# Cross attention's row maxima taken bank by bank, all heads written out, and routing work moved between engines

### Which function is being tuned?

```python
# x: (1, 2048, 256), ctx: (1, 1601, 256), mask all ones
q, k, v = rope(x @ Wqkv.T)                                   # 16 heads x 16
attn = q @ k.T * SCALE + minimum(j - i, 0) * slope[h] * 8.0  # no causal mask: bias 0 above the diagonal
x = layernorm(x + softmax(attn) @ v @ proj_w.T + proj_b)
s = (x @ Wq.T) @ (ctx @ Wk.T).T / sqrt(16)                   # 16 heads, 2048 x 1601
x = layernorm(x + softmax(where(mask, s, -inf)) @ (ctx @ Wv.T) @ Wo.T)
logits = x @ router_w.T                                      # 8 experts, top 2, softmax of the two
h1 = gelu(x @ w1[e].T + b1[e])                               # 256 -> 1024, exact Gelu
x = layernorm(x + sum_over_top2(weight * (h1 @ w2[e].T + b2[e])))
```

### What does the change do?

In cross attention the ring becomes four slots of one bank each. A fill is one matmul of 402 keys and one reduction over 402, so a head has 64 fills, and four columns per query tile keep the partial maxima. The fills' place among scores and values within a key tile is now written as a string of tokens, and the order of the four query blocks within a key tile is chosen anew. Self attention keeps its ring and its sequence. All 16 heads of both attentions are written out on every engine, without a loop.

At routing VectorE builds both halves of the one-hot table `OL`, where GpSimd built the second with 16 instructions; GpSimd takes two products (`OV`) instead. ScalarE evaluates a small Gelu ahead of the first expert tile. The transposes of expert rows run two tiles ahead instead of one, SyncE issues the loads of biases two tiles behind those of weights, and in projection and norm the last groups' transposes and router matmuls are reordered. The part that splits a values batch in parts is there, but with one part. The loads and the constants are left out of the diff.

```diff
...
@@ -86,13 +85,18 @@
 
 
 
-    def __init__(self, nk, chunk, causal):
+    def __init__(self, nk, chunk, causal, single, vparts, sequences):
         self.nk = nk
+        self.single = single
+        self.beats = 1 if single else 2
+        self.slots = 4 if single else 2
+        self.vparts = vparts
+        self.sequences = sequences
         self.chunk = chunk
         self.causal = causal
         self.nu = NQB * nk
         self.nb = nk
-        self.nm = 2 * TT
+        self.nm = (4 if single else 2) * TT
         self.prologue = self.fills(0, self.nm, 1) + [("shift", 0, 0, 1, None)] + self.fills(0, self.first(LEAD), 2)
 
     def first(self, slot):
@@ -105,7 +109,13 @@
         edge = {0: "first"} if first == 0 else {}
         if end == self.nm:
             edge[len(order) - 1] = "last"
+        if self.single:
+            return [("max", n // 8 + TT // 2 * (n // 2 % 2), n // 4 % 2 * 2 + n % 2, ahead, edge.get(i)) for i, n in enumerate(order)]
         return [("max", n // 4 + TT // 2 * (n % 2), n // 2 % 2, ahead, edge.get(i)) for i, n in enumerate(order)]
+
+    def sequence(self, b):
+
+        return self.sequences[self.first((b + LEAD) % self.nb + 1) - self.first((b + LEAD) % self.nb)].split()
 
     def order(self, b):
 
@@ -113,7 +123,13 @@
         if self.causal:
             last = b // 4
             return (last, 2, 3, 1 - last) if last < 2 else (last, 0, 1, 5 - last)
-        return (2, 0, 1, 3) if self.first((b + LEAD) % self.nb) % 2 == 0 else (0, 2, 3, 1)
+        if self.first((b + LEAD) % self.nb + 1) - self.first((b + LEAD) % self.nb) == 4:
+            kinds = (1, 1, 0, 0)
+        else:
+            kinds = (1, 0, 0, 1)
+        lead = self.first((b + LEAD) % self.nb) // 2 % 2
+        free = [[0, 1], [2, 3]]
+        return tuple(free[(kind + lead) % 2].pop(0) for kind in kinds)
 
     def ring_items(self, b, h):
 
...
@@ -167,8 +182,8 @@
         return self.ring_before(before) + len(at) - at[::-1].index(True)
 
 
-SELF = Plan(TT, QB, True)
-CROSS = Plan(NXP // P, XCH, False)
+SELF = Plan(TT, QB, True, False, 1, {2: "m S0 m S1 m S2 m V0 m S3"})
+CROSS = Plan(NXP // P, XCH, False, True, 1, {4: "S0 m m S1 S2 m V0 S3 m", 5: "S0 m S1 m m S2 m S3 m V0"})
 
 
 def layer(nc, x, xT, ctxT, mask, wqkvT, wrotT, wpT, bp, slopes, xwqT, xwkT, xwvT, xwoT, rT, w1T, b1T, w2T, b2,
...
@@ -327,6 +342,7 @@
         B = [banks[:, i * QB:(i + 1) * QB] for i in range(8)]
         S = B[0:SBANKS]
         R = [banks[:, (SBANKS + 2 * i) * QB:(SBANKS + 2 * i + 2) * QB] for i in range(RSLOTS)]
+        R1 = B[SBANKS:SBANKS + 2 * RSLOTS]
         OA = B[7]
         O = B[6:8]
 
...
@@ -457,12 +474,7 @@
         def head_steps(engine, body):
 
 
-            body(0, 0, 0)
-            with engine.Fori(0, HEADS_LOOPED // RING) as it:
-                for c in range(RING):
-                    h = it * RING + (1 + c)
-                    body(h, (1 + c) % RING, it + (1 + c) // RING)
-            for h in range(HEADS_LOOPED + 1, H):
+            for h in range(H):
                 body(h, h % RING, h // RING)
 
 
...
@@ -776,10 +798,11 @@
             pool.wait_ge(s_aux, 15)
             pool.tensor_copy(later[:, 0:TT, :], laterF[:, :, :]).then_inc(s_aux, 1)
 
-            pool.wait_ge(s_seat, 1)
-            for t in range(TT):
-                ins = pool.tensor_scalar(OL[:, TT + t, :], seatLo[:, :], lo[:, 1, t:t + 1], None, ALU.is_equal)
-            ins.then_inc(s_lot, 1)
+            pool.wait_ge(s_oh, 1)
+            for c in range(2):
+                half = slice(c * TT, (c + 1) * TT)
+                pool.tensor_tensor(OV[:, half, 1, :], OH[:, half, :], turns[:, :].unsqueeze(2).to_broadcast([P, TT, NBLK]),
+                                   ALU.mult).then_inc(s_lot, 1)
 
             def gather(i):
                 for j in range(HB2):
@@ -848,20 +871,20 @@
 
 
                     kind, a, b, ahead, edge = item
-                    slot = R[bank % RSLOTS]
-                    if not isinstance(pos, int) or pos >= RSLOTS:
-                        pe.wait_ge(A.freed, pos + (1 - RSLOTS))
+                    slot = (R1 if plan.single else R)[bank % plan.slots]
+                    if pos >= plan.slots:
+                        pe.wait_ge(A.freed, pos + (1 - plan.slots))
                     if kind == "max":
                         c2 = (c + ahead) % RING
                         if edge == "first":
                             pe.wait_ge(A.loaded[c2], loads_due(h, c, ahead))
                         g = a // (TT // 2)
                         col = a % (TT // 2) * P
-                        for n in range(2):
-                            k0 = (2 * b + n) * ch
+                        for n in range(plan.beats):
+                            k0 = (plan.beats * b + n) * ch
                             mm = pe.matmul(slot[:, n * QB:n * QB + ch], QO[64 * g:64 * g + M_ROWS, c2, col:col + P],
                                            KO[64 * g:64 * g + M_ROWS, c2, k0:k0 + ch], start=True, stop=True)
-                            if n == 0:
+                            if n + 1 < plan.beats:
                                 yield
                         mm.then_inc(A.filled, 1)
                     elif kind == "shift":
...
@@ -923,23 +950,19 @@
                     for b in range(plan.nb):
                         beats = []
                         for item in plan.ring_items(b, h):
-                            beats += [(ring_item(item, pos + off, static + off, h, c))] * (2 if item[0] == "max" else 1)
+                            beats += [(ring_item(item, pos + off, static + off, h, c))] * (plan.beats if item[0] == "max" else 1)
                             off += 1
-                        for n in range(3):
-                            if n < len(beats):
-                                next(beats[n])
-                            scores_unit(b, n, h, c)
-                        if len(beats) > 3:
-                            next(beats[3])
-                        if b > 0:
-                            pv_batch(b - 1, h, c)
-                        else:
-                            if not first:
-                                pv_batch(plan.nb - 1, h - 1, (c - 1) % RING)
-                        for beat in beats[4:5]:
-                            next(beat)
-                        scores_unit(b, 3, h, c)
-                        for beat in beats[5:]:
+                        for token in plan.sequence(b):
+                            if token == "m":
+                                if beats:
+                                    next(beats.pop(0))
+                            elif token[0] == "S":
+                                scores_unit(b, int(token[1]), h, c)
+                            elif b > 0:
+                                pv_batch(b - 1, h, c, int(token[1]))
+                            elif not first:
+                                pv_batch(plan.nb - 1, h - 1, (c - 1) % RING, int(token[1]))
+                        for beat in beats:
                             next(beat)
 
                 pos = 0
...
@@ -1008,10 +1032,11 @@
                         turn_stream(g - 2)
                     if call and g >= 3:
                         router(g - 3)
-                for g in range(NG - 2, NG):
-                    turn_stream(g)
-                    if call:
-                        router(g - 1)
+                turn_stream(NG - 2)
+                if call:
+                    router(NG - 3)
+                    router(NG - 2)
+                turn_stream(NG - 1)
                 if call:
                     router(NG - 1)
 
@@ -1041,10 +1066,9 @@
             pe.matmul(B[4][:, 0:E], fill[:, :], later[:, TT, :], start=True, stop=True,
                       skip_group_check=True).then_inc(s_order, 1)
             for n in range(2 * TT):
-                if n == 0:
-                    pe.wait_ge(s_hot, 1)
-                elif n == TT:
-                    pe.wait_ge(s_lot, 1)
+                if n % TT == 0:
+                    pe.wait_ge(s_hot, n // TT + 1)
+                    pe.wait_ge(s_lot, n // TT + 1)
                 mm = pe.matmul(B[0][:, 0:2 * NBLK], OL[:, n, :], OV[:, n, :, :].rearrange("p v b -> p (v b)"),
                                start=(n == 0), stop=(n + 1 == 2 * TT))
             mm.then_inc(s_own1, 1)
@@ -1097,10 +1121,11 @@
             pe.wait_ge(s_we, 16 * E)
             pe.wait_ge(s_own, 2)
             transpose_tile(0)
+            transpose_tile(1)
             for i in range(NTILES):
                 first_layer(i)
-                if i + 1 < NTILES:
-                    transpose_tile(i + 1)
+                if i + 2 < NTILES:
+                    transpose_tile(i + 2)
                 if i:
                     second_layer(i - 1, at)
                 at = expert_at(i)
@@ -1182,12 +1207,12 @@
                     act.activation(varG[:, p, 1, :], varG[:, p, 0, :], ACT.Sqrt).then_inc(s_gsd, 1)
                     if g + 2 < NG:
```

(68 more changed lines are left out.)

### What did one profiled run look like?

The page is one execution under the profiler, slowest core; times in us unless marked ns, Lnnn a source line. Parts: engine busy times, 40 slices in busy tenths (PEclk is TensorE's granted clock), DMA queues, the critical chain, the costliest instruction groups (busy, mean ns, idle before and its releaser), DMA issues.

```text
span 2126.1 us, 35541 instructions
## 1 busy us (share of the span) xinstructions
PE 1815.0 (85%) x10422; PEld 930.1 (44%) x10422; DVE 1372.8 (65%) x2296; ACT 1190.3 (56%) x2400; POOL 360.3 (17%) x575
## 2 busy tenths in 40 slices
PE   6908899999899999987588888888888984999994
PEld 2504334333333333325243333333333244899993
DVE  6506899899898999815578888888888034011113
ACT  1200577777777777774047777777777541333333
POOL 6104022222222222110000000000000003233331
PEclk9956799999999999999579999999999565999997
DMA  6420001100001000002101001000002113566664
GB/s 232 164 101 16 3 25 36 35 28 25 27 26 34 28 35 27 3 1 78 61 32 65 26 21 38 21 27 32 20 31 68 40 42 119 151 204 192 192 193 136
DMA packets 72612, 140.12 MB, mean 66 GB/s; under 512 B 14140, under 2 KB 47309, under 8 KB 70237
## 3 DMA queue, kind: packets, MB, share of 16 engines
q1 hardware_dynamic: 64746, 127.84, 18.1%
q0 software_dynamic: 7712, 10.37, 2.3%
HBM read 109.07 MB, written 28.45 MB: 65 GB/s over the span
## 4 chain that ended last, share of the span: by engine, by line
PE 64%; DVE 17%; issue 6%; DMA 5%; ACT 4%; SPq 3%; POOL 1%; DVEq 0%; POOLq 0%; ACTq 0%
PE banks L910 19%; PE banks L900 16%; PE banks L862 12%; DVE CM L1317 6%; PE banks L1083 5%; PE banks L1093 5%; DMA W<-in_w1T_dram 2%; ACT XT L1149 2%; DVE wset L1324 2%; PE banks L816 2%; DVE skip L1324 2%; DVE CM L1320 2%; PE banks L820 1%; ACT late L1149 1%; PE banks L873 1%
## 5 line engine op out<-in xcount | busy, mean ns | idle before, releaser
L1149 ACT ACTIVATE XT<-banks 128x512 f32<-128x512 f32 x1240 | 671.9, 599 | 354.9 <-PE banks L900 249.6
L862 PE MATMUL banks<-oper 52*128 52x512 f32 (+1 forms) x2048 | 716.8, 446 | 107.5 <-DVE CM L1317 70.2
L900 PE MATMUL banks<-oper 54*128 54x512 f32 x1856 | 702.4, 465 | 37.4 <-ACT XT L1149 17.2
L1317 DVE TENSOR_REDUCE CM<-banks 128x1 f32<-128x804 f32 x512 | 486.4, 991 | 104.5 <-PE banks L862 104.5
L900 PEld LDWEIGHTS banks<-oper 54*128 54x128 f32 x1856 | 320.6, 191 | 428.1 <-ACT XT L1149 241.2
L862 PEld LDWEIGHTS banks<-oper 52*128 52x128 f32 x2048 | 344.1, 197 | 333.8 <-DVE CM L1317 202.9
L1149 ACT ACTIVATE late<-banks 128x512 f32<-128x512 f32 x616 | 337.5, 599 | 117.3 <-PE banks L900 101.3
L910 PE MATMUL banks<-XT,VS 128*32 128x512 f32 x2480 | 346.9, 632 | 2.7 <-ACT XT L1149 1.4
L1224 ACT ACTIVATE HID<-banks,b1E 128x128 f32<-128x128 f32 x312 | 89.1, 369 | 182.8 <-PE banks L1083 182.2
L1490 DVE TENSOR_TENSOR YB<-banks,b2E 128x256 f32<-128x256 f32 x39 | 16.6, 425 | 258.7 <-PE banks L1093 258.7
L910 PE MATMUL banks<-late,VS 128*32 128x512 f32 x1232 | 169.3, 622 | 0.8
(11 more groups left out here) (210 smaller groups left out, 1452.4 us busy)
## 6 DMA issues: line engine op xcount, KB each, us to landing
W<-in_w1T_dram SPq DMA_DIRECT2D x39, 1024.0 KB, 5.5
oper<-kD SPq DMA_DIRECT2D x32, 256.0 KB
W2R<-in_w2T_dram SPq DMA_DIRECT2D x8, 1024.0 KB, 8.5
oper<-kxD SPq DMA_DIRECT2D x32, 208.0 KB
b2E<-in_b_dram SPq DMA_DIRECT2D x39, 128.0 KB
qD<-parts SPq DMA_DIRECT2D x8, 512.0 KB, 2.7
kD<-parts SPq DMA_DIRECT2D x8, 512.0 KB, 2.7
oper<-kD SPq DMA_DIRECT2D x32, 128.0 KB
```

Of the source, the lines that this page charges most:

```text
L862: mm = pe.matmul(slot[:, n * QB:n * QB + ch], QO[64 * g:64 * g + M_ROWS, c2, col:col + P], KO[64 * g:64 * g + M_ROWS, c2, k0:k0 + ch], sta ...
L900: pe.matmul(bank, KO[64 * g:64 * g + S_ROWS, c, b * P:(b + 1) * P], QO[64 * g:64 * g + S_ROWS, c, q0:q0 + QB], start=True, stop=True).then ...
L1149: act.activation(PT[(c * plan.nu + u) % PRING], S[(c * plan.nu + u) % SBANKS], ACT.Exp).then_inc(A.exps, 1)
L1317: dve.tensor_reduce(CM[:, a, b:b + 1], slot.rearrange("p (n k) -> p n k", n=2)[:, :, 0:ch], AX.XY, ALU.max).then_inc(A.freed, 1)
```

### How fast was the old version?

| what | value |
|---|---|
| time, median of 3 runs | 2126.51 us (2116.33 to 2149.73) |
| the profiled execution: time, span | 2127.89 us, 2126.1 us |
| TensorE / VectorE / ScalarE / GpSimd busy over the span | 85% / 65% / 56% / 17% |
| 1180 to 1580 us (cross attention): TensorE / VectorE / ScalarE busy, granted clock | 347.05 / 324.90 / 288.59 us of 400, clock 1.00 |
| the same stretch: from the values batch at 1200.39 us to the one at 1239.33 us, one head | 38.94 us |
| 400 to 800 us (self attention): TensorE / VectorE busy, granted clock | 377.72 / 368.98 us of 400, clock 0.97 |
| 1680 to 1720 us (last heads of cross attention, no maxima): TensorE busy, granted clock | 37.40 us of 40, clock 0.50 |
| 1720 to 2080 us (norm, routing, experts): TensorE busy, granted clock | 320.77 us of 360, clock 0.92 |

### Faster or slower?

Run time went down by 5.5%.

| what | before | after |
|---|---|---|
| time, median of 4 runs | 2129.68 us (2116.33 to 2149.73) | 2009.99 us (1996.16 to 2020.26) |
| ratio of the times, 95% interval | | 0.9445 [0.9387, 0.9503] |
| span of the profiled execution, mean granted clock | 2126.1 us, 0.911 | 2018.5 us, 0.916 |
| TensorE / VectorE / ScalarE busy | 85% / 65% / 56% | 89% / 69% / 58% |

The kernel is 5.6% faster. It takes 2,010 us where 2,066 us were forecast, and the range ended at 2,035 us.

What follows compares the result with a forecast made beforehand. TensorE was taken to set the pace in cross attention, idle while VectorE freed slots. Cross attention 32, self attention 20, routing 6, table load and transposes 2: 2,126 - 32 - 20 - 6 - 2 = 2,066 us, range 2,035 to 2,102.

Steps and rivals of the forecast that it cites:

- The step that failed: Cross attention: two thirds of TensorE's wait for VectorE to free slots goes, 2.5 us per head, 35 us in all.
- Its rival: Cross attention: narrow reductions take 0.58 us or more, VectorE needs 39 to 41 us per head; about 2,140 us, chance 0.05.
- The prologue of cross attention: Before cross attention's heads: it runs at VectorE's pace with more reductions and costs about 3 us.
- Writing out the heads: Self attention: removes the gap and half-speed stretch at each loop turn, about 5 us, four turns, 20 us; cross attention nothing.
- Routing: Routing: VectorE builds GpSimd's half of the table, 13.92 us on the chain, about 6 us sooner.
- the Gelu table: Ahead of the first Gelu: the table load of 1.28 us moves off the chain.
- the transposes: Reordered transposes: bring perhaps 1 us.

### Why was the prediction wrong in size and right in direction?

The forecast was 2,066 us, a gain of 60 us; the kernel took 2009.99 us, a gain of 120 us.

**The main cause of the measured outcome.** In cross attention TensorE waited for a free slot of the ring of maxima, and with four slots of one bank in place of two slots of two banks this wait is gone. Its idle time per head fell from 5.2 us (52.95 of 400 us, at 38.95 us per head) to 0.9 us (9.61 of 380 us, at 34.61 us), while its busy time per head stayed at 33.8 and 33.7 us. A head takes 4.34 us less, 61 us in fourteen heads. With the new slots and the old order of fills and scores a head took 35.8 us, so the slots carry 3.2 us of it. With the new order on the old slots it took 43.0 us, so the order adds its 1.1 us only once the slots are narrow. With two narrow slots it took 48.7 us at full clock, so the narrow reduction does not help by itself: it needs more than two fills in flight.

**The step that failed: a third of the wait was left standing.** The forecast saw this wait (37.5 of 400 us, 3.7 us per head) and took two thirds of it as gone, 2.5 us per head and 35 us in fourteen heads, with no reason given for the third that stays. Measured were 4.34 us and 61 us. All of the wait went: the idle time ahead of the fills fell from 3.9 us per head to nothing, which is 54 of the 61 us. The idle time ahead of the scores fell from 1.2 to 0.9 us per head, another 5 us. The forecast put nothing down for it; with the new slots alone the waits for ScalarE there were gone too, so they hung on the slots. How far a head could shrink stood in the profile of before: TensorE was busy for 33.8 us of it and VectorE for 31.6 us, so a wait between the two could go altogether. That TensorE's busy time stayed at 33.8 us was the work of the new order, to which the forecast gave no term: with the slots alone it was 34.8 us, and fourteen heads would have gained 45 us.

**Its rival did not come.** The danger named was that narrow reductions do not overlap and take 0.58 us or more. One lasts 566 ns (577 ns were worked out), but they come every 0.502 us, at the lower end of the 0.50 to 0.55 us assumed. VectorE needs 33.3 us of a head of 34.6 us (365.43 / 380 x 34.61), close to its own limit.

**The prologue of cross attention had the wrong sign.** It was expected to cost 3 us more, as it would run at VectorE's pace with more reductions. The 32 wide reductions of the first head took 33.7 us, since VectorE waited 0.23 us for TensorE ahead of each pair; the 64 narrow ones ran without a gap and took 31.0 us. From self attention's last head to cross attention's first the time fell by 7.5 us, and with 4.3 us for the first head of cross attention, which lies in that stretch, some 3 us remain. The same stretch holds the reordered projection and norm, and it varied by 2 us between the two profiles of the kernel after, so the 2.7 us of the reductions are the part that is shown.

**Writing out the heads came out in size, not in its parts.** 20 us were forecast for self attention, as four turns of the loop at 5 us. 19.0 us were measured, and with the written-out heads alone in the kernel before it was 19 us again, with cross attention unchanged at 38.92 us per head. But TensorE stood still for a turn only three times, since a loop of four passes has three turns in between. They cost 4.6, 4.9 and 6.8 us (the last with the head behind it), and the other 2.6 us are 0.2 to 0.6 us in each of the other heads of the loop. That the sum agrees within 1 us is partly luck.

**Routing came out smaller and the expert tiles were left out.** The forecast had 8 us for routing, the Gelu table and the transposes. By the first expert matmul only 4.8 us were gained; the wait for the one-hot tables fell by 4.2 us (16.4 to 12.2) where 6 were forecast. Behind it came 6.7 us that the forecast did not have, 11.5 us over the whole rest. 5.1 us of that are idle time of TensorE in the expert tiles, 2.6 us for weights and 2.5 us for transposed rows, and both waits are gone in the kernel after, where the loads of biases are issued behind those of weights and the transposes run two tiles ahead. Which of the two edits ended which wait was not tried.

**TensorE's clock was left out.** The last two heads of cross attention have no fills. In the profile of before they took 97.8 us, mostly at half clock, after 79.3 us. That 18.5 us is no work saved: with the same instructions, and only the loop gone, those two heads took 71.1 us in another execution, where the clock stayed at full speed. Executions differ by this clock. Eighteen executions of the kernel before lie between 2102.93 and 2149.73 us; the mean clock goes from 0.926 in the fastest down to 0.898 at 2147.72 us. At like clock, 0.922 before and 0.923 after, the spans are 2106.2 us and 2006.8 to 2008.7 us, which is 97.5 to 99.4 us apart. By this, about 20 of the 120 us between the medians are clock, and the range, whose low end was a gain of 91 us, would have missed even without it. Eight executions of the kernel after had mean clocks of 0.916 to 0.932, higher than most of before; how much of that the change brings and how much is chance was not separated.

Put together for the two profiled executions, which are 107.6 us apart, 47.6 us more than the 60 us forecast: 26 us by the waits in cross attention, about 6 us by the prologue and what surrounds it (the 3 us of cost that did not come and the 3 us gained), 3.5 us behind the last head, less 1 us in self attention, 18.5 us of clock in the last two heads, and less 5.1 us ahead of the first head, again clock. That is 48 us. The other 12 us to the medians come from the executions profiled: the one of after was 10 us slower than its median, and the one of before 2 us faster.

### What carries over to other kernels?

When one engine fills PSUM for another and neither is busy all of the time, the wait between them is a matter of how the buffer is handed back, and the whole of it can go. So add up what each engine is busy for per head (33.8 and 31.6 of 38.95 us here): the larger sum is about how far the head can shrink, and a forecast that leaves some of the wait standing needs a reason. Hand buffers back in the smallest piece that the consumer can work on, and keep as much in flight; half the depth cost 14 us per head (48.7 against 34.6 us). An order of matmuls is tuned for its buffers: the new order gained 1.1 us per head with narrow slots and lost 4.1 us with wide ones, so measure the two together. And a transfer in the chain of waits is not a wait of its own length: the weights' 5.80 us there were at most 0.4 us of idle time on TensorE.

### What did the runs show of the hardware?

**With matmuls added, the clock stayed up in the one profile taken.** The two last heads of cross attention took 67.5 us at granted clock 1.00 with fills that nobody needed, and 79.3 and 77.7 us in two profiles without them. But it stayed at 1.00 without them in one profile as well, that of the kernel before with its heads written out, where they took 71.1 us; so the fills are not shown to be the cause. In the profile of before TensorE's last fill ended at 1648.7 us, it stood idle for 1.82 us up to 1650.49 us, and from 1652 us on its clock was 0.50 for 82 us, though it was busy for 37.40 of 40 us from 1680 us on. The written-out kernel had the same idle 1.82 us at the same place and kept its clock. The Trainium skill, "TensorE: Matmul & The Clock Gate", section "HAM oscillation — how this bites in real kernels", tells of a kernel that falls back to half rate in its waits for data and advises to restructure or pad its loop, so that more work lies between the waits and the clock stays up. The profile with added fills agrees, but the one of before differs: there the engine stayed at half speed while it was almost always busy. What decides at which moment the clock falls was not settled.

**What the slow clock costs.** If the clock is always either 1.00 or 0.50, the two levels that the rows show, the mean granted clock of an execution gives an estimate of its time at half clock: twice the share missing from 1, times the span. Between the extremes of before (2101.1 us at 0.926, 2146.0 us at 0.898) this is 311 and 438 us, so 127 us at half clock cost 44.9 us, or 0.35 us each. Between the extremes of after (1994.4 us at 0.932, 2018.5 us at 0.916) it is 24.1 us for 68 us, again 0.35. The same section of the Trainium skill puts the penalty at half of the throttled time; the measurement is lower here.

**A turn of the loop on a long body.** In self attention TensorE stood still three times, once at each turn, for 2.5 to 3.1 us:

```profile
549.21 0.49 PE L862 MATMUL banks<-oper 52*128 52x512 f32 x1 [3.10 <-issue]
```

The clock was at 0.50 for 3 to 10 us behind it, and a turn cost 4.6, 4.9 and 6.8 us. In cross attention, with the same loop, heads of the loop took 38.95 us and written-out heads 38.92 us. Why the turn is hidden there was not tried.
